# Copying the group sums out of their banks on ScalarE, adding them on GpSimd, and forming the value messages on VectorE

### Which function is being tuned?

```python
# layer 1: graph attention, 4 heads of 32 (the list also holds a loop at every node)
e = jax.nn.leaky_relu(a_src[src] + a_dst[dst], NEG_SLOPE)
m = jax.ops.segment_max(e, dst, num_segments=N)
e = jnp.exp(e - m[dst])
s = jax.ops.segment_sum(e, dst, num_segments=N)
alpha = e / (s[dst] + 1e-16)
msg = h[src] * alpha[:, :, None]
out = jax.ops.segment_sum(msg, dst, num_segments=N).reshape(N, H * C)
...
# layer 2: attention, 8 heads of 16
attn_exp = jnp.exp(attn - jnp.max(attn, axis=0, keepdims=True))
attn_sum = jax.ops.segment_sum(attn_exp, row, num_segments=n)
attn = attn_exp / (attn_sum[row] + 1e-08)
out = jax.ops.segment_sum(attn[:, :, None] * v[col], row, num_segments=n)
```

### What was edited?

In the two passes, ScalarE copies each group's sum from its bank into one of two places in a buffer in SBUF (drain), and GpSimd adds that place into the accumulator (add). TensorE may reuse a bank once its sum is copied. VectorE no longer adds. In "value", the product of weights and rows moves from GpSimd to VectorE, and TensorE's lag goes from 1 to 2. TensorE in "gat", and GpSimd for its add, read the block number one group at a time instead of eight per iteration; VectorE reads none.

```diff
--- before.py
+++ after.py
@@ -1336,6 +1336,9 @@
 
 
     used = {"logit": scored}.get(kind, matched)
+    pool_adds = kind in ("gat", "value")
+    cleared, drained = k.sem(n + "cleared"), k.sem(n + "drained")
+    shares = k.wk[:, 256:256 + 2 * width].rearrange("p (s c) -> p s c", s=2) if pool_adds else None
 
     with nc.Block() as block:
         def load_quarter(sp, i, q):
@@ -1380,6 +1383,18 @@
                 wts = k.gat[:, ring(j):ring(j) + G, C:C + H2].unsqueeze(3).to_broadcast([P, G, H2, D2])
                 pool.tensor_tensor(rows, rows, wts, ALU.mult).then_inc(ready, 1)
 
+            def add(g, i, j):
+
+                b = block_number(pool, g, j)
+                pool.wait_ge(drained, g + 1)
+                wait(pool, added, g)
+                mine = k.acc[:, bass.ds(b * width, width)]
+                pool.tensor_tensor(mine, mine, shares[:, j % 2, :], ALU.add).then_inc(added, 1)
+
+            if pool_adds:
+                pool.wait_ge(cleared, 1)
+                turns(pool, [({"gat": 6, "value": 3}[kind], add)])
+                return
             if kind == "value":
                 turns(pool, [(0, message)])
                 return
@@ -1425,12 +1440,18 @@
                                                   scale=k.gat[:, ring(j) + t, C + hd:C + hd + 1])
                 last.then_inc(ready, 1)
 
+            def drain(g, i, j):
+
+                act.wait_ge(matched, g + 1)
+                wait(act, added, g - 1)
+                act.activation(shares[:, j % 2, :], agg[j % sum_ring][:, 0:width], ACT.Copy).then_inc(drained, 1)
+
             if kind == "sum":
                 return
             turns(act, {"max": [(0, diagonals)],
-                        "gat": [(3, exp_scores), (0, turn_hot)],
+                        "gat": [(3, exp_scores), (0, turn_hot), (6, drain)],
                         "logit": [(0, turn_hot)],
-                        "value": [(0, weights)]}[kind])
+                        "value": [(0, weights), (3, drain)]}[kind])
 
         @block.tensor
         def _(pe):
@@ -1460,7 +1481,7 @@
                 if kind == "max":
                     wait(pe, reduced, g + 1 - MAX_RING)
                 else:
-                    wait(pe, added, g + 1 - sum_ring)
+                    wait(pe, drained if pool_adds else added, g + 1 - sum_ring)
                 if kind == "sum":
                     arrived(pe, i, j)
                 else:
@@ -1484,13 +1505,15 @@
 
             turns(pe, {"gat": [(5, multiply), (5, idle), (2, look), (0, turn)],
                        "logit": [(2, look), (0, turn)],
-                       "value": [(1, multiply)]}.get(kind, [(0, multiply)]),
-                  reads={"gat": 2, "logit": 2}.get(kind))
+                       "value": [(2, multiply)]}.get(kind, [(0, multiply)]),
+                  reads={"logit": 2}.get(kind))
 
         @block.vector
         def _(dve):
             def make_hot(g, i, j):
 
+                if pool_adds:
+                    wait(dve, matched, g + 1 - GB)
                 for t in range(G):
                     last = dve.tensor_scalar(k.oneh[:, ring(j) + t, :], k.ramp[:, :],
                                              k.loc[:, bass.ds(i * BODY + G * j + t, 1)], None, ALU.is_equal)
@@ -1555,8 +1578,11 @@
             def message(g, i, j):
 
                 dve.wait_ge(weighed, g + 1)
-                rows = k.gat[:, ring(j):ring(j) + G, 0:C].rearrange("p t (h c) -> p t h c", h=H1)
-                wts = k.gat[:, ring(j):ring(j) + G, C:C + H1].unsqueeze(3).to_broadcast([P, G, H1, D1])
+                heads = {"gat": H1, "value": H2}[kind]
+                rows = k.gat[:, ring(j):ring(j) + G, 0:C].rearrange("p t (h c) -> p t h c", h=heads)
+                wts = k.gat[:, ring(j):ring(j) + G, C:C + heads].unsqueeze(3).to_broadcast([P, G, heads, C // heads])
+                if kind == "value":
+                    arrived(dve, i, j)
                 dve.tensor_tensor(rows, rows, wts, ALU.mult).then_inc(ready, 1)
 
             def multiply_endpoints(g, i, j):
@@ -1592,15 +1618,17 @@
                 link(dve, dve.tensor_copy(k.maxa[:, :], k.asrc[:, :, :].rearrange("p b h -> p (b h)")))
             elif width:
                 link(dve, dve.memset(k.acc[:, 0:NB * width], 0.0))
+                if pool_adds:
+                    dve.sem_inc(cleared, 1)
             turns(dve, {
                 "sum": [(0, make_hot), (2, add)],
                 "max": [(2, reduce_peaks), (0, make_hot), (0, diagonal), (2, take_peaks)],
-                "gat": [(3, sum_scores), (4, message), (3, lean_scores), (0, make_hot), (3, lower_scores), (6, add),
+                "gat": [(3, sum_scores), (4, message), (3, lean_scores), (0, make_hot), (3, lower_scores),
                         (3, bound_scores)],
                 "logit": [(3, multiply_endpoints), (4, scale_logits), (0, make_hot), (4, cut_logits),
                           (3, sum_heads)],
-                "value": [(0, make_hot), (3, add)]}[kind],
-                reads={"max": 2, "gat": 6, "value": 3}.get(kind))
+                "value": [(0, make_hot), (1, message)]}[kind],
+                reads={"max": 2}.get(kind))
 
 
 def gather_phase(nc, k, name, rows, strips, total):
```

### What did one profiled run look like?

One profiled execution on the slowest core, in us unless ns is written; L12 is line 12 of the kernel. 1 busy time (PEld: TensorE's weight loads), 2 busy tenths in 40 slices (PEclk: granted clock), 3 DMA queues, 4 the chain that ended last, 5 costly groups with the idle time before them and its releaser, 6 DMA issues. The chain is left out here.

```text
span 18587.6 us, 247512 instructions
## 1 busy us (share of the span) xinstructions
PE 10460.8 (56%) x45199; PEld 7352.3 (40%) x45200; DVE 8389.8 (45%) x36079; ACT 3813.3 (21%) x12262; POOL 6922.4 (37%) x7336
## 2 busy tenths in 40 slices
PE   5555555510001666397767777788854444446667
PEld 4444444400001666244322222477743333336534
DVE  6333333300002888801256666666654444457721
ACT  0111111100000222000057677422211111111100
POOL 1444444477775000000056666300005555545400
PEclk8555555555555555598888888877766666668778
DMA  0000000000001666475544444422214444444345
GB/s 21 1 1 1 1 1 1 1 25 2 19 18 53 195 195 195 139 289 205 184 102 90 89 90 89 74 63 63 64 53 123 121 121 121 122 102 119 106 156 190
DMA packets 1812382, 1676.68 MB, mean 90 GB/s; under 512 B 271444, under 2 KB 1664048, under 8 KB 1773712
## 3 DMA queue, kind: packets, MB, share of 16 engines
q1 hardware_dynamic: 1291008, 1199.97, 21.0%
q0 software_dynamic: 234960, 339.86, 8.4%
q10 hardware_dynamic: 286272, 135.29, 2.5%
HBM read 1160.30 MB, written 514.00 MB: 90 GB/s over the span
## 5 line engine op out<-in xcount | busy, mean ns | idle before, releaser
L1395 POOL DMA_INDIRECT room<-tab_h,idx x1664 | 1592.5, 957 | 4367.3 <-POOLq L2115 3444.3
L1395 POOL DMA_INDIRECT acc<-tab_kv,idx x1664 | 1593.7, 958 | 3143.1 <-POOLq L2115 2041.2
L1474 PE MATMUL banks<-acc,room 128*128 128x512 f32 x3328 | 1801.7, 685 | 782.5 <-DVE acc L1511 425.9
L852 POOL DMA_INDIRECT by_src<-big,h x1568 | 1529.1, 975 | 1842.3 <-DVE h L580 1393.2
L1424 ACT ACTIVATE acc<-ident,room 128x128 f32<-128x128 f32 x5824 | 1762.2, 388 | 842.1 <-DMA x<-in_x 263.1
L1495 DVE TENSOR_SCALAR room<-ramp,loc 128x128 f32<-128x128 f32 x6656 | 1811.3, 317 | 256.4 <-issue 253.5
L852 POOL DMA_INDIRECT by_dst<-x,h x1568 | 1668.8, 1064 | 530.9 <-issue 498.8
L1146 DVE SCALAR_TENSOR_TENSOR acc<-acc,h,banks 128x128 f32<-128x128 f32 x3966 | 1081.5, 343 | 1500.3 <-remote 1214.5
L1476 PE MATMUL banks<-room 128*128 128x132 f32 (+1 forms) x6656 | 1329.2, 349 | 577.7 <-DVE acc L1505 292.5
L1442 PE MATMUL banks<-ident,room 128*128 128x128 f32 x3328 | 917.4, 369 | 1039.9 <-DVE room L1495 909.3
L1476 PEld LDWEIGHTS banks<-room 128*128 128x128 f32 x6656 | 1151.3, 248 | 689.5 <-DVE acc L1505 344.1
(11 more groups left out here) (411 smaller groups left out, 15880.3 us busy)
## 6 DMA issues: line engine op xcount, KB each, us to landing
big<-cells SPq DMA_DIRECT2D x262, 1568.0 KB
cells<-acc SPq DMA_DIRECT2D x1985, 64.0 KB, 1.5
cells<-acc ACTq DMA_DIRECT2D x1984, 64.0 KB
head_rows<-room SPq DMA_DIRECT2D x416, 264.0 KB
room<-head_rows SPq DMA_DIRECT2D x416, 264.0 KB, 2.9
acc<-w_rows SPq DMA_DIRECT2D x208, 512.0 KB
value_rows<-acc SPq DMA_DIRECT2D x416, 256.0 KB
room<-value_rows SPq DMA_DIRECT2D x416, 256.0 KB, 2.9
```

Of the source, the lines that this page charges most:

```text
L852: pool.indirect_dma_start(self.target, bass.IndirectOffsetOnAxis(self.slots[:, t:t + 1], axis=0), self.rec[:, t, :], None).then_inc(self.s ...
L1395: pool.indirect_dma_start(far[:, m % BODY, 0:row], None, table, bass.IndirectOffsetOnAxis(k.idx[:, m:m + 1], axis=0)).then_inc(k.gathered[ ...
L1474: last = pe.matmul(k.psum[G * (j % MAX_RING) + t][:, :], oh, rhs, start=True, stop=True)
```

### What were the times without the change?

| what | value |
|---|---|
| time before, median of 3 runs | 18,589.14 us (18,584.43 to 18,602.45) |
| the profiled execution, its own time | 18,589.42 us |
| its span in the profile | 18,587.6 us |
| TensorE / VectorE / ScalarE / GpSimd busy, of the span | 56% / 45% / 21% / 37% |
| mean granted TensorE clock, whole span | 0.664 |
| "gat", us 12,150 to 13,400: TensorE / VectorE / ScalarE / GpSimd busy, clock | 1,075 / 799 / 330 / 0 us, 0.79 |
| "value", us 16,930 to 17,430: the same | 338 / 378 / 97 / 270 us, 0.82 |

### What happened to the run time?

The edit cost 5.4% of the run time.

The changed kernel takes 19,588.66 us (median of 8 runs, 19,578.69 to 19,597.63) against 18,590.59 us for the kernel before, measured beside it (8 runs): a ratio of 1.0537, 95% interval 1.0525 to 1.0548, or 998 us more. In the two traces "gat", from the first to the last filler matmul, goes from 1,768.5 us (11,923.1 to 13,691.6) to 2,903.6 us (11,937.4 to 14,841.0), 1,135 us more; "value", from the first to the last copy of weights, goes from 921.5 us (16,688.2 to 17,609.7) to 789.6 us (17,838.8 to 18,628.4), 132 us less. Together they are 1,003 us more, of the 1,011 us by which the two traced executions differ.

What follows compares the result with a forecast made beforehand. A ring through TensorE, turn_hot and drain was to bound "gat", where TensorE and VectorE had shared the bound: 400 us more there, 110 us less in "value", +290 us in sum, 18,880 us; range 18,700 to 19,220 us.

Steps and rivals of the forecast that it cites:

- a ring closes: In "gat", multiplying group g-5 needs the bank freed by g-7's drain, behind turn_hot, which waits for TensorE; the period becomes a sum.
- The sum at full clock: In "gat", TensorE 1.65 us, turn_hot 0.38, drain 0.30, handovers 0.1: 2.43 us a group, 2,022 us in all, 245 more.
- With the clock staying at this pass's mean of 0.79: In "gat", TensorE's part grows to 2.1 us, the group to 2.9 us, the loss to about 610 us; 400 was taken.
- the prediction's other terms: In the "gat" ring, besides TensorE's part: turn_hot 0.38 us, drain estimated at 0.30 us from half size, handovers 0.1 us.
- "value": right in size: In "value", a group was to go from 1.11 us to about 0.97 us, 110 us less for the pass.
- The case on the other side: If the drain mostly falls beside TensorE's queued work, "gat" runs at 1.9 us a group, 200 us less; kernel 18,290 us.
- GpSimd's add as half the size of its message: In "value", GpSimd's 0.63 us message gives way to an add of half the size and a read of one number.

### Why the prediction missed the size

**The main cause.** The loss comes from "gat", and it has two parts that hang together. The drain that frees TensorE's bank stands in ScalarE's list behind the copy of the turned one-hots, and that copy waits for TensorE's last work of the same turn; so TensorE, ScalarE and TensorE again work one after the other. With TensorE standing still for 0.69 us of every 3.50 us, its clock is at 0.50 through the pass, where it was 0.79 in the mean. With one filler matmul (work whose result nobody reads) put where TensorE stood still, and the relay left as it was, the clock was 1.00, the pass fell from 2,904 to 1,885 us and the kernel from 19,589 to 18,548 us: the low clock is 1,019 of the 1,135 us that "gat" lost, and the relay at full clock only 116 us. With the drain moved to the front of ScalarE's list and nothing else changed, the relay was gone, the clock was 1.00 without any added work, the pass took 1,330 us and the kernel 18,001 us. The 116 us are a net figure: the change also took away the stops for block numbers and the lower clock behind each of them. At the same clock of 1.00 the relay costs 1,885 less 1,330 us, which is 555 us.

**That a ring closes: right.** The prediction read from the lists and lags that the multiply would have to wait for turn_hot and the drain of ScalarE's turn before, and that the period becomes a sum. The timeline shows just this order, and the reordering alone takes it away.

**The sum at full clock: a little high.** It was put at 2.43 us for a group; with the filler the full clock gives 2.25 us (2.27 us in the mean of the pass). TensorE's part was 1.56 us (12,802.08 to 12,803.64) instead of 1.65, and turn_hot and drain overlap: from the start of the one to the end of the other it is 0.56 us (12,803.68 to 12,804.24) instead of 0.68. Thus 116 us, where 245 were expected.

**The clock: the step that failed.** "With the clock staying at this pass's mean of 0.79" was the worst case in the prediction, 610 us, and 400 us was taken between that and the full clock. Measured, the clock was 0.50 through the whole pass. 0.79 is no state of the engine. The trace before shows the mixture, here for TensorE alone (stretch, PE busy, clock, DMA share, GB/s):

```profile
12506.00:12508.00 2.00, 2.00 (x17) 1.00 0.42 86
12508.00:12510.00 2.00, 0.33 (x2) 1.00 0.17 49
12510.00:12512.00 2.00, 1.28 (x11) 0.99 0.00 0
12512.00:12514.00 2.00, 2.00 (x10) 0.50 0.51 134
...
12516.00:12518.00 2.00, 2.00 (x19) 1.00 0.52 123
```

TensorE ran without a gap at 1.00, stopped for a block read from 12,508.3 to 12,510.7 us, fell to 0.50 just behind the stop, ran without a gap and rose again. The change takes those stops away and puts a shorter one into every turn, and there was no ground to carry the mean over. What the lower level costs stood in the trace before as well: at a clock of 0.50 TensorE's part, multiply to transposes, takes 2.69 us (12,801.43 to 12,804.12), against 1.65 us at full clock.

```profile
12801.43 1.09 PE L1476 MATMUL banks<-room 128*128 128x132 f32 x4
...
12803.45 0.67 PE L1442 MATMUL banks<-ident,room 128*128 128x128 f32 x2
```

With the prediction's other terms (0.38, 0.30 and 0.1 us) that makes 3.47 us for a group, about 1,110 us more for the pass. Measured after, TensorE's part is 2.81 us (from the multiply at 13,000.39 to the end of the transposes at 13,003.20), and with 0.69 us of standing still this makes 3.50 us; 832 groups of that are 2,912 us, close to the measured 2,904. The two levels, each held for the whole pass, were the two cases to price: 245 us by the prediction's own sum, where 116 were measured, and about 1,110 us, where 1,135 were.

The Trainium skill, page "TensorE: Matmul & The Clock Gate", section "What's actually happening", says that the throttled state is the default and that activity releases it, and lists two states. The stretches agree: 0.50 from the start to the end of "gat" after, 1.00 with the filler from the pass's first turns on, and 0.79 only where both levels alternate. In its section "HAM oscillation — how this bites in real kernels" the page speaks of long gaps that let a warm engine fall back; what went with the low clock here was a short one, 0.69 us, in every turn of a pass that began at the lower level.

**"value": right in size.** The prediction took 0.97 us for a group and 110 us; it is 0.94 us and 132 us in the trace, and with the change made in this pass alone the kernel took 18,435 us, 129 us less than before. How 0.97 was reached, and which engine would set the pace, the prediction did not say, so the hit is in part luck: VectorE sets it, without idle time, and TensorE's clock was 1.00 where it had been 0.82.

**The case on the other side.** A faster kernel was tied to a drain that falls beside TensorE's queued work, with 18,290 us. The order of the list excludes it; with the drain put first it is what happens, and then the kernel is faster still, at 18,001 us: the stop for block numbers is gone and the clock stays at 1.00.

### What carries over to other kernels?

When a wait moves to another engine, read what stands ahead of the releasing stage in that engine's list: a stage that itself waits for the engine to be released turns two overlapping lists into a relay. Here the place of one stage in the list, with the same work, made the difference between 18,001 and 19,589 us. A mean clock was a mixture of two levels here, and it did not carry over to the changed rhythm; price the pass at each level, from rows at that level, and try a filler matmul in the place where the engine would stand still.

### What did the runs show of the hardware?

The relay's order of work ran at either clock. In the kernels told of here "gat" began at the lower level, with some turns in which TensorE ran almost without a gap. With one filler it ran so from 11,909 us until about 11,921 us; then the clock rose, and it stayed at 1.00 although from then on TensorE stood still for 0.4 to 0.5 us of every 2.3 us. With the drain first, and no filler, it ran so from 11,904 us and the clock rose at about 11,914 us. In the kernel after it ran so from 11,933 to 11,942 us; then it stood still in every turn, and the clock stayed at 0.50. The first stretches of "gat", of the kernel after and then with the filler (length, PE busy, clock, DMA share, GB/s):

```profile
11940.00:11950.00 10.00, 8.02 (x33) 0.50 0.24 57
11950.00:11960.00 10.00, 7.93 (x33) 0.50 0.12 27
```

```profile
11910.00:11920.00 10.00, 10.00 (x44) 0.50 0.01 2
11920.00:11930.00 10.00, 8.27 (x55) 0.93 0.22 55
11930.00:11940.00 10.00, 7.63 (x51) 1.00 0.26 59
```

Whether the kernel after would hold 1.00 by itself once it got there, so that a filler in the first turns alone would do, was not tried.

Reading block numbers one at a time in the kernel after, on GpSimd and on TensorE's queue (nanoseconds, min, median and max):

```profile
L1293 POOLq TENSOR_LOAD <-block_dst x832: 284/289/502, 11930.8 to 14840.4; - x167
L1293 PEldq TENSOR_LOAD <-block_dst x832: 296/303/489, 11931.8 to 14833.4; - x167
```

A read of eight took 1,933 ns in the kernel before, so one by one they are not cheaper; but spread over the turns, and with the drain put first, they left only 13.3 us of "issue" before the multiply in 438 groups, against 174.9 us in 585 groups before.

The prediction spoke of GpSimd's add as half the size of its message of 626 ns. The add took 463 ns in "gat" and 678 ns in "value", more than that message, where VectorE never rests and its make_hot took 383 ns instead of 281; the message on VectorE did not lengthen (412 ns, against 418 in "gat"). The Trainium skill, page "SBUF — State Buffer", section "SBUF: two separate sides", says that VectorE, for some of its operations, and GpSimd share one pair of ports under an exclusive lock. The add and make_hot fit that, the message does not show it, and no run here separates it from other causes.
